# One exponential to a bank in the second softmax pass, parts of q and k both sent out ahead of the gathers, and new order tables

**Trace summary.** How to read it: one execution, slowest core, us unless ns; L and a number is a source line. 1 busy time by engine, 2 the same in 40 slices (tenths; PEclk the granted TensorE clock), 3 DMA queues, 4 the chain that set the end, 5 groups by cost and what they waited for, 6 DMA issues and landing times.

```text
span 5536.1 us, 59724 instructions
## 1 busy us (share of the span) xinstructions
PE 4198.8 (76%) x22316; PEld 2100.7 (38%) x22316; DVE 3915.4 (71%) x7151; ACT 2348.7 (42%) x3087; POOL 953.2 (17%) x413
## 2 busy tenths in 40 slices
PE   4578787878777777787779577968778678669769
PEld 2124434334243343442425243524334235416316
DVE  6998866365789986546687997675577898864563
ACT  3334242433665424254375342524547353244344
POOL 2632000000333300000052330000024530000000
PEclk8878887778898877898889787979889888879789
DMA  3311111111221111101121220121112210201100
GB/s 137 107 62 32 39 22 34 20 27 22 69 65 62 59 35 22 39 19 23 28 89 33 68 76 18 22 40 22 29 51 75 75 62 5 56 19 22 40 19 5
DMA packets 129585, 241.90 MB, mean 44 GB/s; under 512 B 16657, under 2 KB 52497, under 8 KB 122769
## 3 DMA queue, kind: packets, MB, share of 16 engines
q1 hardware_dynamic: 129296, 238.09, 16.3%
HBM read 208.53 MB, written 29.49 MB: 43 GB/s over the span
## 4 chain that ended last, share of the span: by engine, by line
PE 30%; DVE 23%; ACT 7%; issue 4%; DMA 3%; POOL 1%; SPq 1%; DVEq 0%; POOLq 0%; ACTq 0%
DVE arena L1555 6%; PE bank L1800 5%; PE bank L1790 5%; ACT arena L1688 4%; PE bank L1637 3%; DVE arena L825 2%; PE bank L1611 2%; DVE bank L817 2%; PE bank L1061 2%; PE bank L1051 2%; PE bank L788 1%; DMA parts<-arena 1%; PE bank L1537 1%; DMA arena<-parts 1%; DVE small L501 1%
## 5 line engine op out<-in xcount | busy, mean ns | idle before, releaser
L834 POOL TENSOR_TENSOR arena<-arena 128x1024 f32<-128x1024 f32 x256 | 767.3, 2999 | 900.2 <-DVE arena L825 899.3
L1555 DVE TENSOR_REDUCE arena<-bank 128x2 f32<-128x1024 f32 (+3 forms) x768 | 788.1, 1083 | 164.2 <-PE bank L1543 110.1
L1688 ACT ACTIVATE arena<-bank 128x1024 f32<-128x1024 f32 (+3 forms) x768 | 693.4, 919 | 448.0 <-PE bank L1611 303.1
L523 POOL TENSOR_TENSOR small<-small,mhalf 128x4 f32<-128x4 f32 x120 | 127.6, 1063 | 3636.0 <-DVE small L506 3635.9
L788 PE MATMUL bank<-arena,consts 128*128 128x512 f32 x1024 | 571.9, 692 | 204.7 <-POOL arena L834 204.7
L825 DVE TENSOR_TENSOR_SCAN arena<-arena,bank 128x1024 f32<-128x1024 f32 x256 | 583.8, 2283 | 22.7 <-PE bank L788 13.2
L1537 PE MATMUL bank<-arena 48*128 48x512 bf16 (+3 forms) x1536 | 335.8, 454 | 290.3 <-DVE arena L1555 261.5
L1811 ACT ACTIVATE arena<-bank,weights 128x512 f32<-128x512 f32 x512 | 348.3, 687 | 472.5 <-PE bank L1790 463.4
L1790 PE MATMUL bank<-arena,weights 128*128 128x512 f32 x1024 | 516.1, 624 | 18.8 <-ACT arena L1811 18.7
L1800 PEld LDWEIGHTS bank<-weights,arena 128*128 128x128 f32 x4096 | 476.2, 192 | 63.4 <-issue 63.0
L1800 PE MATMUL bank<-weights,arena 128*128 128x128 f32 x4096 | 483.3, 276 | 9.2 <-DVE arena L1824 9.1
(11 more groups left out here) (277 smaller groups left out, 5593.1 us busy)
## 6 DMA issues: line engine op xcount, KB each, us to landing
arena<-rows_dram SPq DMA_DIRECT2D x512, 256.0 KB, 3.2
parts<-arena SPq DMA_DIRECT2D x128, 192.0 KB, 4.2
arena<-parts SPq DMA_DIRECT2D x128, 192.0 KB
arena<-parts SPq DMA_DIRECT2D x128, 128.0 KB
arena<-in_tables SPq DMA_DIRECT2D x32, 256.0 KB, 2.8
arena<-parts SPq DMA_DIRECT2D x128, 64.0 KB
weights<-in_wts SPq DMA_DIRECT2D x1, 7644.0 KB, 27.8
X<-in_x SPq DMA_DIRECT2D x8, 256.0 KB, 2.8
```

Source lines behind the costliest of these rows:

```text
L834: g.tensor_tensor(BX(s, n), BX(s, n), CB(s, n).unsqueeze(1).to_broadcast([P, 2, T]), ALU.mult).then_inc(c.raises("state_c"), 1)
L1555: v.tensor_reduce(minus_max(s)[:, qt, 2 * a2:2 * a2 + 2], both_banks(s, k, n), AXX, ALU.max, negate=True).then_inc(c.drains(2 * k + 1), 1)
L1688: a.activation(quad_probs(s, kt, two, n), both_banks(s, 0, n), ACT.Exp, scale=SCORE_SCALE).then_inc(c.drains(1), 1)
```

**Timings so far.**

- median of 3 runs: 5549.18 us
- profiled execution: 5537.84 us, span 5536.1 us
- PE busy: 4198.8 us (76%)
- DVE busy: 3915.4 us (71%)
- ACT busy: 2348.7 us (42%)
- POOL busy: 953.2 us (17%)
- mean granted clock of TensorE: 0.841
- DMA queue of the kernel: 238.09 MB, 16.3% of 16 engines

**Computes.**

```python
# L1_ffn (twice) and, with a causal mask, L1_attn_b (once)
scores = jnp.einsum('bhqd,bhkd->bhqk', q, k) / jnp.sqrt(jnp.float32(HD))
attn_w = jax.nn.softmax(scores, axis=-1)
ctx = jnp.einsum('bhqk,bhkd->bhqd', attn_w, v)
...
# L1_attn_a, retention
retention = jnp.einsum('bhsd,bhtd->bhst', q, k) * SCALING
retention = retention * decay[None]
out = jnp.einsum('bhst,bhtd->bhsd', retention, v)
```

**Patch.** It has three parts. `stack_y` sends out the parts of q and of k before it issues any gather, each with a semaphore of its own. The second softmax pass works by banks: each score product signals its own bank, and one exponential of at most 128x512 drains each bank, where one of at most 128x1024 drained both. In a causal attention the mask products of a bank follow its score product directly. All five tables of the order are new; one line of them is shown.

```diff
@@ TURNS: all five tables replaced
-        "111111011110011100010110110000111111110001000101110000000000011110000001100001111100010101010101010010111110011110000000"
...
+        "111101100110000110110110001111111100011111001011100000011100101010010000001010001111000000000000000001010000111011110100"
...
@@ stack_y
-            for n, (parts_at, at, name) in enumerate(((QP, QS, "q_parts"), (KP, KS, "k_parts"))):
-                yield
-                nc.sync.wait_ge(c.sem(name), c.past(name))
-                for par in range(2):
-                    nc.sync.dma_start(parts_dram[s][n][par].rearrange("k p t -> p k t"),
-                                             three(s, parts_at)[half * par:half * par + half, :, :]).then_inc(c.raises("parts_out", 16), 16)
-                yield
-                nc.sync.wait_ge(c.sem("parts_out"), c.nth("parts_out", 32 * (n + 1)))
-                if n:
-                    yield
-                    nc.sync.wait_ge(c.sem("ones"), c.nth("ones"))
-                for par in range(2):
...
+            yield
+            nc.sync.wait_ge(c.sem("q_parts"), c.past("q_parts"))
+            parts_out(c, s, 0, QP, "q_out")
+            yield
+            nc.sync.wait_ge(c.sem("k_parts"), c.past("k_parts"))
+            parts_out(c, s, 1, KP, "k_out")
+            yield
+            nc.sync.wait_ge(c.sem("q_out"), c.nth("q_out", 32))
+            gather_stack(c, s, 0, QS)
+            yield
+            nc.sync.wait_ge(c.sem("k_out"), c.nth("k_out", 32))
+            yield
+            nc.sync.wait_ge(c.sem("ones"), c.nth("ones"))
+            gather_stack(c, s, 1, KS)
@@ ret_pair_s
-            a.wait_ge(c.sem("parts_out"), c.past("parts_out"))
+            a.wait_ge(c.sem("q_out"), c.past("q_out"))
+            a.wait_ge(c.sem("k_out"), c.past("k_out"))
@@ attend_t
-                    yield
-                    pe.wait_ge(c.drained(1), c.fill_before(1, 2 * kt + two))
                     for par in range(2):
                         r = head_rows(par, NMAX)
+                        yield
+                        pe.wait_ge(c.drained(par), c.fill_before(par, 2 * kt + two))
                         last = pe.matmul(bank(s, par)[:, 0:T - q0], stacks(s, KS)[r, a2, kt * P:(kt + 1) * P],
                                          stacks(s, QS)[r, a2, q0:T], start=True, stop=not causal)
-                    if causal:
-                        for half in range(2):
-                            n = 64 * (half + 1)
-                            for par in range(2):
-                                r = slice(64 * par, 64 * par + 64)
+                        if causal:
+                            r = slice(64 * par, 64 * par + 64)
+                            for half in range(2):
+                                n = 64 * (half + 1)
                                 last = pe.matmul(bank(s, par)[:, 0:n], half_ident[r, half, :], half_mask[r, half, 0:n],
                                                  start=False, stop=half == 1)
-                    last.then_inc(c.fills(1), 1)
+                        last.then_inc(c.fills(par), 1)
@@ attend_s
-                    yield
-                    a.wait_ge(c.filled(1), c.fill(1, 2 * kt + two))
-                    if two == 0:
...
-                    a.activation(quad_probs(s, kt, two, n), both_banks(s, 0, n), ACT.Exp, scale=SCORE_SCALE).then_inc(c.drains(1), 1)
+                    for par in range(2):
+                        yield
+                        a.wait_ge(c.filled(par), c.fill(par, 2 * kt + two))
+                        if two == 0 and par == 0:
...
+                        a.activation(quad_probs(s, kt, two, n)[:, par, :], bank(s, par)[:, 0:n], ACT.Exp,
+                                     scale=SCORE_SCALE).then_inc(c.drains(par), 1)
```

More of the change, by code:

```diff
@@ new lines @@
+        "000000000000000000111000111110111101111001111011110111100111100110100000000000101011111000000000111110101011000110011001"
+        "010101100101010110001010110011111111000100000111011011111111111111111110111111111001111101111011111001101111111111111111"
+        "111111111000001001000010100001100100100101010010101001010100111111111011111111110111111110001100000000000000000100000011"
+        "111100100000000000000000000000000011111001100101010101010101010101010101011011111110101111000100111111111111111111100000"
@@ new lines @@
+        "110101101010101010101001010101011100110110101101011010101101010110101111101111111110001000000000100001000010000100000000"
+        "010011000110000000000000000000000000000111100011001001011001110011001011011010101010101100010000100011000101000000000001"
+        "100000001111111111111111101111100100000111111110111000111111111111100101111011111011110111011011110110110100000010100000"
+        "011000011111000011010011001011011110001110011010110100011101110100011101001010100110000000000000000000000000000000011101"
@@ new lines @@
+        "111100111100000000111001000010000000100000000011000000100000000010000100001011001100000010101001111110001100000100000000"
+        "000000000000000000011100110000011100000100100000000000000000000000000000100000100000001000010000100001000010100111001000"
+        "001000000001001110000010100100001000010010001000010111011011111101011111111100010011111111110011000000001001110001001110"
+        "001010000100100001101101011011001111111111111111111111111111111110110000000111111111100000000000000000011100001111100111"
@@ new lines @@
+        "100111100111100111100111100111101110000100100000000101110000001000000000000000000001111100100101010101011010101010010100"
+        "100101001100101011010101000110100101000011111111111111111111111000001110101101010011010100101101100111011011010101100110"
+        "010110101010110100111111111000100100000001000010000100000000000001000001000000000000000000000000000100001000010111111111"
+        "111110111110111110111110111111110001001000000000101111110100000000000000111110110010110110001101011001111111111111101100"
@@ new lines @@
+        "110000101110111000111111111111001101101101111101101101111101101101111101111010110110111010111101100000111111110110001111"
+        "100000001111100000011000011011110110001110110100011010101000001000001001100001100001000110000010000000000011111111111111"
+        "111101100011110111110010111101111011111110110001111111110101110101111000111111110000000010100100000000100100000000000011"
+        "001111111101000001001110111111101110001000000000000000000000000000000001111110101101000011111100000000000010110000001111"
@@ new lines @@
+        "100010001100100000000000000000000011100100000010000100001000001000001000010000010000100000100001000010000010000101001111"
+        "011010001110000000000000011100000111000001100000111001010011000101101111100000001011111111110000001001110010100010000101"
+        "001100110011001100110011001100111101111110001001000000000000000000010011100000100111000001001000000001011100000001001101"
+        "010100001000000001011111110111111111111111111111111101100000111111111100000000000001110011111011110111101111011110111101"
@@ new lines @@
+        "111011010011000101110010000011111100011001001001010010000110000110000110000010100011000001100001100101001010101001010000"
+        "010000000000011100110111111101110111110111101111111111111101111011111111111111111110111101111011110100101000010100000111"
+        "111111111111111111111111111111111111100110000001001111110010000000000011111111111111111111111111111111111100111111111111"
+        "111111111111111111111111111111111111111111111111111111111111111111111000000000111111001011111111111111111111111111111111"
@@ new lines @@
+        "111100111011011110111101111011111011110111110111101111111110111111111011111000111111110101100000011000111011111111111111"
+        "000111110011101100111001101111100111000100100000010001111111001001110000000000000110011000100011001000010000100001010011"
+        "100001100001001111011000111100000001110000000101010100100100000100011101000111010010011100100111111111101000001011111101"
+        "110111101111111111111111111000110000000000000100111000000000010000111000110011110000011111110000101111111001011100111110"
@@ new lines @@
+        "011101001100111111111100110000101101111100110000000001111111100011110110110011110000011110011110011110011001000000000000"
+        "000100010000000000100111100000000000000000000000011110101111010111100011011010101010101100101011110001000001000110000000"
+        "100000111011111111100110110111111111111111111011110010111000111011111111111111111111111111110000010011000010100001110001"
+        "101101111101111100110011101111100111001101001011101111100000000000000000010011111110000000000000000000000000011111010101"
@@ new lines @@
+        "101010101101010110101011010101101100110101101010000100011111011000011111111111111111111111110000011100111011010101101010"
+        "110101011010101101111010110101101010110101101001100111110000000000000000000111110001010010100100101010010101010010011000"
```

(124 more changed lines are left out.)

133 lines of the change are left out of this document (11 added, 122 removed).

**Effect.** Slower: a run takes 1.9% more time than it did.

The changed kernel takes 5654.77 us (median of 4 runs, 5640.4 to 5661.77) beside 5549.59 us for the kernel before: a ratio of 1.0186, 95% interval 1.017 to 1.0201. It is 1.9% slower. The profiled execution took 5661.77 us, with a mean granted clock of 0.820 where it was 0.841.

The account below looks back on a forecast made before the run. No engine was taken to bound the whole kernel, the chain of waits being spread over PE 30%, DVE 23% and many lines. Terms of -55, -25 and +15 us summed to -65 us, 5485 us, range 5400 to 5580.

Parts of the forecast that it names:

- the split second pass: Second softmax pass: with a bank each, PE fills one while ACT drains the other; about 100 us gained, 45 lost: -55 us.
- the stacks: Stack transfers: q and k parts sent ahead land in about 4 us, q gathers fill the wait: -25 us.
- the new order tables: Order of both sequences everywhere: no row prices it; put at +15 us because the old order was fitted to old durations.
- 131 us more: Second-pass exponentials on ACT: two of 599 ns for one of 1026 ns, 0.17 us more, over 768 pairs.
- a third of 327 us on the chain: Second softmax pass: 327 us lies on the path; overlap of PE and ACT gives back a third, about 100 us.
- Ten stacks on the chain at 2 to 3 us each: Stack gathers: ten or so of the 32 lie on the chain and gain 2 to 3 us each, -25 us.
- The way to the other side: Whole kernel: strongest case for a slower result, from fuller PE, extra ACT work and unforeseen waits: 5600 us; slower had 0.20.
- The split products filling PE: Second-pass score products: coming apart, they fill PE, at 76% and the largest part of the chain; part of the 5600 us case.
- the work of ScalarE: Second-pass exponentials: the extra 131 us of ACT lies where ACT paces both sequences; part of the 5600 us case.
- the new order meets waits: Order of both sequences: it meets waits that it did not foresee; part of the 5600 us case.

Follow-up runs that it names:

- the split kernel: The kernel before with only a product and an exponential for each bank in the second softmax pass, old stacks and order tables kept: 5556.13 us, ratio 1.0013.

**Why the prediction was wrong.**

**The forecast** was 5485 us, 1.2% faster, as the sum of three terms: -55 us for the split second pass, -25 us for the stacks, +15 us for the new order tables. The time was 5655 us. The step that failed is the third: "the new tables change the order of both sequences everywhere, and no row prices them. I put them at +15 us". The order is the main cause of the outcome. Two kernels that do the same work, both with the new stacks and one exponential over both banks, took 5539 us in the old order and 5652 us in the new one: 113 us, against a whole loss of 105. With the old order kept, the split alone changed nothing (ratio 1.0013, 0.9997 to 1.0029), and sending the parts out ahead of the gathers alone gained 0.2%. In the new order the split changed nothing either: 5655 us with it, 5652 us without.

**Where in the order it is.** A kernel that followed the new order up to the first attention, about 650 us, and the old one from there took 5533 us, level with the old order. One that followed the new order only in its last 1200 us or so took 5586 us, 47 us above the old order by the medians, or 64 us by the ratios to the kernel before that ran beside each. About half of the loss thus lies in the last 1200 us or so, and the rest between the two cuts. Seen from the traces, the second softmax passes became longer: from the first to the last score product, summed over the 24 attentions, 1417 us in the old order and 1567 in the new, with the same instructions. Passes of the two streams can overlap in time, so these 150 us need not all be on the clock.

**What the order does.** A piece of the new order shows it. From 4013 to 4045 us of the changed kernel PE's pieces are all of one stream's row maxima, and from 4052 to 4124 all but wholly of its second pass; of the other stream PE does nothing in the first and next to nothing in the second, between the last pieces of its expert layer and the first ones behind it. That layer's products take 170 us from first to last, where twelve other layers of its kind take 69 to 120. The changed kernel in these two stretches, then the kernel before in one where row maxima run against an expert layer, and in one where they run all but alone (stretch, us, busy us of PE, PEld, DVE, ACT and POOL, granted clock, then the DMA share and GB/s):

```profile
4013.00:4045.00 32.00, 18.33 (x196) 9.07 (x196) 26.91 (x41) 0.27 (x1) 0.00 (x0) 0.54 0.01 2
4052.00:4124.00 72.00, 56.62 (x368) 23.93 (x367) 20.08 (x74) 27.62 (x70) 5.84 (x5) 0.53 0.03 8
```

```profile
3825.00:3857.00 32.00, 26.15 (x164) 17.38 (x163) 21.98 (x45) 5.50 (x8) 1.01 (x1) 0.93 0.00 1
...
3647.00:3683.00 36.00, 18.88 (x72) 3.85 (x72) 36.00 (x33) 0.00 (x0) 0.00 (x0) 0.50 0.31 60
```

PE is busy 18 of 32 us at a clock near its lower level (1.2 of 2.4 GHz is 0.5) where against the expert layer it is busy 26 of 32 at 0.93. The last row says that the old order has such stretches too, at 0.50 there; the two orders differ in how much of the time is such, as the sums below say. The first of the changed kernel's stretches begins with PE standing before a stack that hasn't landed, with nothing of the other stream to do (start, us, engine, line, idle before it):

```profile
4009.19 3.73 PE L1827 MATMUL bank<-weights,arena 128*128 128x128 f32 x32
...
4015.03 0.23 PE L1563 MATMUL bank<-arena 48*128 48x128 bf16 x2 [2.11 <-DMA arena<-parts]
...
4015.39 1.02 DVE L1581 TENSOR_REDUCE arena<-bank 128x2 f32<-128x256 f32 x2 [8.55 <-PE bank L1569]
```

Over the two kernels that do the same work, the runs of VectorE's instructions that stayed with one stream for over 20 us came to 1216 us, 409 of them idle, in the old order and to 1745 us, 716 of them idle, in the new one. In the account of PE, the loss of 118 us between the two profiled executions is 67 us more idle time and 51.5 us more busy time for the same matmuls at a lower granted clock. The Trainium skill (TensorE: Matmul & The Clock Gate, section "What's actually happening") says that the clock's default is the throttled one, and that activity releases it; the row maxima alone, PE busy 57% at 0.54, and those against an expert layer, 82% at 0.93, agree with it in direction; the long second pass alone, busy 79% at 0.53, does not.

What is shown is that the order costs, that its part ahead of the first attention does not, and that its last part does. That the one-stream stretches are the reason is a reading of the traces; no run changed them alone, and how much the lower clock costs by itself was not tried.

**The split of the second pass** was forecast at -55 us, as overlap of PE and ScalarE won, less the cost of more exponentials and of products that come apart. Each part was seen: alone in the old order it took the matmuls' own wait for the exponentials from 176 to 80 us (676 to 407 us with the weight loads' waits, which overlap theirs), raised ScalarE's time for the exponentials from 693 to 742 us (the forecast had 131 us more), and PE's time for the score products from 311 to 416 us. The mistake is that a third of 327 us on the chain was counted as gain: the 96 us that the waits gave, the products that came apart took back with 105. The Trainium skill (TensorE: Matmul & The Clock Gate, section "Part 3: Packing small matmuls — row/col tiling") has products in different row groups start about 4 ns apart; so most pairs did before the change, by 3 to 4 ns. Putting the pair together again behind both waits, in the changed kernel with its two exponentials to a pair, made it 76 us slower: there the separate start is worth more than the overlap.

**The stacks** were forecast at -25 us and gave about 12 in the old order (3 to 21 by the interval): right in kind, half in size. The parts land in a median of 2.8 us for 4.2, PE's weight loads wait 9.5 us for the gathers instead of 32, and ScalarE's 18.5 us of waiting for the stores are gone. Ten stacks on the chain at 2 to 3 us each was too much: of some 40 us less waiting on the engines only a part was on the path. In the new order the weight loads' wait is 83 us.

**The way to the other side** that was named, 5600 us, had three legs. The split products filling PE and the work of ScalarE were not it, as the changed kernel without the split is as slow; the third, that the new order meets waits, was, and it should have had more than 15 us and a fifth of the chances.

**What to carry to other kernels.**

A table that fixes the order of two streams on every engine is a change of its own: it has to be timed with the code held still. Here it cost 113 us, where each of the two edits that it came with, alone in the old order, moved the time by 12 us or less. Before a wait is priced as gain, look at what takes its place on the same engine; here 96 us of the matmuls' waits fell away, 105 us of their busy time came in, and the time stayed. When two tables are compared, look for stretches in which an in-order engine serves one stream alone, and read its granted clock there.

**What the runs showed of the hardware that was not expected.**

One exponential over 512 columns takes 597 to 599 ns by its own record, but two in a row took 1.09 us together (the timeline of the split kernel), so splitting 128x1024 (1.02 us) in two cost 0.07 us there and not 0.17. The mean granted clock differed by 0.013 between two orders of the same work, 0.837 and 0.824, and in single stretches of 30 to 70 us in which PE was busy 57% and 79% it was 0.54 and 0.53. Around the second of them, in the changed kernel, it had been at the higher level from 4049 us, fell to the lower one at 4056 us with no idle gap of PE over 0.7 us in between, and stayed there until 4124 us.
